# A fused network of attention, Fourier and state-space layers: the last attention's first scores in quads, the mixer kernels made earlier, two image norms computed as one

## What was changed

The scores of the first eight heads of the last attention are issued as two groups of four (`first_scores`), heads 8 and 9 after them, over six banks instead of three; the loop begins at pair 5. The matmuls and copies that make the mixer kernels move from behind the scores of L1's attention to the second group norm, and the two mixer matrices swap their buffers. The scale of L1's second image norm is computed from the variance of the first. The unread matmuls are placed otherwise.

```diff
+def score_bank(h):
+    return h % 6 if h < 2 * LAG else h % 3
...
-        mixer_matrix = ([fwd[:, c, :] for c in range(4)], [t[:, :] for t in (x2, x3, x4, x5)])
+        mixer_matrix = ([t[:, :] for t in (x2, x3, x4, x5)], [fwd[:, c, :] for c in range(4)])
...
             for n in range(2):
                 if n:
+                    sp.wait_ge(sem("attn_spec_ps"), 1)
+                else:
                     sp.wait_ge(sem("weighed"), B)
-                else:
-                    sp.wait_ge(sem("attn_spec_ps"), 1)
...
# GpSimd
-            for n in range(5):
+            inverse_root(aff[:, 4:5], aff[:, 9:10])
+            for n in range(4):
                 inverse_root(aff[:, 3:4], aff[:, 0:1])
...
# ScalarE: these lines stood after the q_ready copies, with bank 2
+            act.wait_ge(sem("kernel_ps"), 1)
+            for down in range(2):
+                for across in range(2):
+                    nc.scalar.copy(kernels[...], ps[0:2, 4, :]...).then_inc(sem("kernels"), 1)
             act.wait_ge(sem("pick_max"), 1)
...
# TensorE
                 ins.then_inc(sem("xnT_ps"), 1)
+            idle_early(6, 1)
             pe.wait_ge(sem("p0_in"), 16)
...
             rows_of_two(1)
+            idle_early(0, 2)
             for b in range(2):
                 scores0(b, b)
...
-            idle_early(1, 3)
+            pe.wait_ge(sem("kernel_w"), 1)
+            pe.wait_ge(sem("inv_in"), 16)
+            for c in range(4):
+                ins = mm(ps[0:2, 4, :], kernel_w[:, c, :], inv[:, c, :], start=(c == 0), stop=(c == 3))
+            ins.then_inc(sem("kernel_ps"), 1)
             pe.wait_ge(sem("tn_ready"), 1)
...
+            pe.wait_ge(sem("kernels"), 4)
             pe.wait_ge(sem("xtok_high"), 1)
...
# behind the scores of L1's attention
-            pe.wait_ge(sem("kernel_w"), 1)
-            pe.wait_ge(sem("inv_in"), 16)
-            for c in range(4):
-                ins = mm(ps[0:2, 2, :], kernel_w[:, c, :], inv[:, c, :], start=(c == 0), stop=(c == 3))
-            ins.then_inc(sem("kernel_ps"), 1)
...
-            keep_clock(3, 2)
-            keep_clock(3, 1, N)
+            keep_clock(3, 4)
             pe.wait_ge(sem("prob_ready"), 1)
...
             ins.then_inc(sem("g3_ps"), 1)
-            keep_clock(1, 8)
+            keep_clock(1, 3)
             pe.wait_ge(sem("lin_dve"), 1)
...
# TensorE, last attention
             pe.wait_ge(sem("keys_ready"), 1)
+            first_scores(range(0, 4))      # half 0 of all heads named, then half 1; heads 6 and up wait for max3
             keys(0, 1)
+            keep_clock(4, 1)
+            first_scores(range(4, 8))
+            pe.wait_ge(sem("zp_ready"), 1)
+            keep_clock(7, 1)
             pe.wait_ge(sem("zeroed"), 4)
-            for k in range(PAIRS + OUT3 - 7):
+            pe.wait_ge(sem("keys_ready"), 2)
+            turn_max(0)
+            first_scores(range(8, 2 * LAG))
+            pe.wait_ge(sem("zmax3"), 1)
+            keys(1, 0)
+            keep_clock(7, 1)
+            for k in range(LAG, PAIRS + OUT3 - 7):
...
+                            if k == LAG:
+                                pe.wait_ge(sem("max3"), 2 * LAG)
...
-                if k < LAG:
-                    keep_clock(5, 1)
-                elif k < WEIGHED3:
-                    if k == LAG:
-                        pe.wait_ge(sem("zp_ready"), 1)
+                if k < WEIGHED3:
                     keep_clock(7, 1, N)
...
# VectorE, ahead of attn_ps
+            link(V.tensor_tensor(aff[:, 7:8], col["attn_norm_g"], col["attn_norm_g"], ALU.mult))
+            link(V.tensor_tensor(aff[:, 8:9], col["attn_norm_g"], col["norm2_g"], ALU.mult))
+            link(V.tensor_scalar(aff[:, 7:8], aff[:, 7:8], EPS, None, ALU.add))
             dve.wait_ge(sem("attn_ps"), 1)
             link(V.tensor_tensor(norm[:, :], ps[:, 0, :], y1[:, :], ALU.add))
-            image_scale(norm[:, :], "attn_norm_g")
-            link(V.tensor_scalar(aff[:, 4:5], mv[:, 1:2], aff[:, 1:2], aff[:, 1:2], ALU.mult, ALU.mult))
-            inverse_root(V.tensor_scalar(aff[:, 3:4], aff[:, 4:5], EPS, None, ALU.add))
-            link(V.tensor_scalar(aff[:, 5:6], aff[:, 0:1], col["norm2_g"], aff[:, 1:2], ALU.mult, ALU.mult))
+            link(V.bn_stats(bn6[:, :], norm[:, :]))
+            link(V.bn_aggr(mv[:, :], bn6[:, :]))
+            V.tensor_scalar(aff[:, 4:5], mv[:, 1:2], aff[:, 7:8], EPS * EPS, ALU.mult, ALU.add).then_inc(sem("variance"), 1)
+            V.tensor_scalar(aff[:, 3:4], mv[:, 1:2], EPS, None, ALU.add).then_inc(sem("variance"), 1)
+            norms[0] += 1
+            dve.wait_ge(sem("inverse_root"), norms[0])
+            link(V.tensor_tensor(aff[:, 5:6], aff[:, 9:10], aff[:, 8:9], ALU.mult))
             link(V.tensor_scalar(aff[:, 6:7], mv[:, 0:1], aff[:, 5:6], col["norm2_b"], ALU.mult, ALU.subtract))
             V.tensor_scalar(m0[:, ::-1], norm[:, :], aff[:, 5:6], aff[:, 6:7], ALU.mult, ALU.subtract).then_inc(sem("m0_ready"), 1)
+            norms[0] += 1
+            dve.wait_ge(sem("inverse_root"), norms[0])
+            link(V.tensor_tensor(aff[:, 1:2], aff[:, 0:1], col["attn_norm_g"], ALU.mult))
```

More of the change, by code:

```diff
@@ L381, in build @@
         kernel_w, kernels = sb("kernel_w", P, 4, 2), sb("kernels", 2, 2 * IH, 2 * IW)
-        mixer_matrix = ([fwd[:, c, :] for c in range(4)], [t[:, :] for t in (x2, x3, x4, x5)])
-        bn6, mv, aff = sb("bn6", P, 6), sb("mv", P, 2), sb("aff", P, 7)
+        mixer_matrix = ([t[:, :] for t in (x2, x3, x4, x5)], [fwd[:, c, :] for c in range(4)])
+        bn6, mv, aff = sb("bn6", P, 6), sb("mv", P, 2), sb("aff", P, 10)
         zeo = tile2(0, 2 * PIX).rearrange("p (h a c) -> p h a c", a=2, c=C)
@@ L698, in _ @@
                 ins.then_inc(sem("w_ready"), 1)
+            act.wait_ge(sem("kernel_ps"), 1)
+            for down in range(2):
+                for across in range(2):
+                    nc.scalar.copy(kernels[:, down * IH:(down + 1) * IH, across * IW:(across + 1) * IW],
+                                   ps[0:2, 4, :].rearrange("p (h w) -> p h w", w=IW)).then_inc(sem("kernels"), 1)
             act.wait_ge(sem("pick_max"), 1)
@@ L722, in _ @@
                                      scale=float(QH * QW) ** -0.5).then_inc(sem("q_ready"), 1)
[L723 to L727, removed]
             act.wait_ge(sem("s1_less_max"), 1)
@@ L1195, in scores @@
                 q, r = h // 4, slice(32 * (h % 4), 32 * (h % 4) + 32)
-                return mm(ps[:, h % 3, t * N:(t + 1) * N], zr[r, q // 4 * N + t * P:q // 4 * N + (t + 1) * P], wq[r, q % 8, :],
+                return mm(ps[:, score_bank(h), t * N:(t + 1) * N], zr[r, q // 4 * N + t * P:q // 4 * N + (t + 1) * P], wq[r, q % 8, :],
                           start=True, stop=True, tile_position=(32 * (h % 4), 0))
@@ L1242, in _, with first_scores @@
             pe.wait_ge(sem("keys_ready"), 1)
+            def first_scores(heads):
+                for half in range(2):
+                    for h in heads:
+                        if half == 0 and h >= 6:
+                            pe.wait_ge(sem("max3"), h - 5)
+                        ins = scores(h, half)
+                        if half:
+                            ins.then_inc(sem("s3_ps"), 1)
+            first_scores(range(0, 4))
             keys(0, 1)
+            keep_clock(4, 1)
+            first_scores(range(4, 8))
+            pe.wait_ge(sem("zp_ready"), 1)
+            keep_clock(7, 1)
             pe.wait_ge(sem("zeroed"), 4)
-            for k in range(PAIRS + OUT3 - 7):
+            pe.wait_ge(sem("keys_ready"), 2)
[5 more added lines that the diff above has]
+            for k in range(LAG, PAIRS + OUT3 - 7):
                 a, s = 2 * k, 2 * (k - LAG)
@@ L1251, in _ @@
                     if plain:
-                        if half == 0 and k >= 2:
+                        if half == 0:
                             pe.wait_ge(sem("max3"), a - 2)
@@ L1266, in _ @@
                     if plain:
-                        if half == 0 and k >= 1:
+                        if half == 0:
                             pe.wait_ge(sem("max3"), a - 1)
@@ L1277, in _ @@
                             ins.then_inc(sem("st3_ps"), 1)
-                if k < LAG:
-                    keep_clock(5, 1)
-                elif k < WEIGHED3:
-                    if k == LAG:
-                        pe.wait_ge(sem("zp_ready"), 1)
+                if k < WEIGHED3:
                     keep_clock(7, 1, N)
-                if k % 2 and 0 <= (k - 3) // 2 < QUADS3:
-                    if k == 3:
-                        pe.wait_ge(sem("keys_ready"), 2)
+                if k % 2 and (k - 3) // 2 < QUADS3:
                     if k % 8 in (5, 7) and k // 8 + 1 < B:
@@ L1657, in row_max @@
                 dve.wait_ge(sem("s3_ps"), h + 1)
-                V.tensor_reduce(negm[:, h // 4 % 2, :, 32 * (h % 4)], ps[:, h % 3, :].rearrange("p (t n) -> p t n", t=2),
```

(1 more changed line is left out.)

## The program it belongs to

```python
x = x + L0_conv(_gn(x))          # attention over the 256 pixels of each of 8 images
x = x + L1_conv(_gn(x))          # Fourier heads, attention, projection, two Fourier mixers
t = _to_tokens(x)
t = t + L2_attn(_ln_t(t))        # linear attention
t = t + L2_ffn(_ln_t(t))         # causal spectral filters ("stu")
t = t + L3_attn(_ln_t(t))        # softmax attention, 16 heads x 8 images
t = t + L3_ffn(_ln_t(t))         # 8 experts, top 2
# inside L1_conv, after its attention:
attn = fno_layer(attn, proj_w, ..., (H, W))
attn = instance_norm(attn + tokens, attn_norm_g, attn_norm_b)
m = instance_norm(attn, norm2_g, norm2_b)
m = fno_layer(m, mixer_w1, ..., norm=(mixer_norm_g1, mixer_norm_b1), act=_gelu)
m = fno_layer(m, mixer_w2, ..., norm=(mixer_norm_g2, mixer_norm_b2))
out = instance_norm(m, mixer_out_g, mixer_out_b) + attn
# inside L3_attn:
att = softmax(q @ k.T);  out = att @ v
```

## Where the time went without the edit

| what | value |
|---|---|
| median of 3 runs | 387.5 us |
| profiled execution, its own time | 387.65 us |
| its span in the profile | 385.9 us |
| TensorE busy | 350.5 us (91%) |
| VectorE, ScalarE, GpSimd busy | 257.4 us (67%), 177.1 us (46%), 85.8 us (22%) |
| chain that ended last, by engine | PE 68%, DVE 14%, DMA 4%, POOL 4%, ACT 3%, SPq 3% |
| the same by line, first entries | L1196 18%, L1217 9%, L1169 8%, L1004 5%, L875 5%, DMA x<-mix_shifted 4% |
| granted TensorE clock, 40 slices of 9.6 us, in tenths | 9957999999999999999989999999999999999986 |

### One profiled run, no edit

How to read it: one execution, slowest core, us unless ns; L and a number is a source line. 1 busy time by engine, 2 the same in 40 slices (tenths; PEclk the granted TensorE clock), 3 DMA queues, 4 the chain that set the end, 5 groups by cost and what they waited for, 6 DMA issues and landing times.

```text
span 385.9 us, 7425 instructions
## 1 busy us (share of the span) xinstructions
PE 350.5 (91%) x3005; PEld 203.4 (53%) x3005; DVE 257.4 (67%) x509; ACT 177.1 (46%) x368; POOL 85.8 (22%) x166
## 2 busy tenths in 40 slices
PE   4689689999998999899999999999999999998890
PEld 2464345464464556446957465555555555553480
DVE  4785759997143482800052778989899898964867
ACT  2575339413464241000024076776767767665221
POOL 4874088007020010000000001112111121124306
PEclk9957999999999999999989999999999999999986
DMA  7900000000222000000000000000000000000000
GB/s 246 392 1 3 0 1 2 0 0 2 37 94 101 16 2 4 0 0 2 0 0 2 2 3 2 2 2 3 2 2 2 3 3 2 2 3 0 0 2 27
DMA packets 5045, 9.26 MB, mean 24 GB/s; under 512 B 2322, under 2 KB 2962, under 8 KB 4626
## 3 DMA queue, kind: packets, MB, share of 16 engines
q1 hardware_dynamic: 5012, 8.79, 6.4%
HBM read 8.51 MB, written 0.54 MB: 23 GB/s over the span
## 4 chain that ended last, share of the span: by engine, by line
PE 68%; DVE 14%; DMA 4%; POOL 4%; ACT 3%; SPq 3%; issue 2%; POOLq 0%; DVEq 0%; ACTq 0%
PE ps L1196 18%; PE ps L1217 9%; PE ps L1169 8%; PE ps L1004 5%; PE ps L875 5%; DMA x<-mix_shifted 4%; PE ps L1208 3%; SPq L455 3%; PE ps L1202 2%; PE ps L1190 2%; POOL arena L623 2%; PE ps L1054 1%; DVE wT L1428 1%; PE ps L1228 1%; ACT arena L744 1%
## 5 line engine op out<-in xcount | busy, mean ns | idle before, releaser
L1658 DVE TENSOR_REDUCE negm<-ps 128x2 f32<-128x512 f32 x128 | 85.7, 676 | 18.5 <-PE ps L1196 17.3
L800 ACT ACTIVATE probT<-ps 128x512 f32<-128x512 f32 x128 | 69.5, 594 | 39.8 <-PE ps L1202 39.8
L1202 PE MATMUL ps<-zmax,wq 32*128 32x256 f32 x512 | 75.7, 400 | 0.0
L1196 PE MATMUL ps<-wq,zr 32*128 32x256 f32 x512 | 75.4, 400 | 0.0
L1196 PEld LDWEIGHTS ps<-wq,zr 32*128 32x128 f32 x512 | 47.4, 184 | 27.6 <-DVE negm L1658 14.9
L875 PE MATMUL ps<-inv,pack_c 128*128 128x512 f32 (+2 forms) x112 | 50.3, 571 | 0.9 <-DVE stat L1397 0.9
L607 POOL TENSOR_TENSOR o<-raw,recipT 128x256 f32<-128x256 f32 x32 | 23.5, 735 | 122.2 <-DVE recipT L1680 101.7
L1202 PEld LDWEIGHTS ps<-zmax,wq 32*128 32x128 f32 x512 | 47.9, 184 | 2.2 <-issue 1.2
L1217 PE MATMUL ps<-probT,zp 128*32 128x256 f32 x512 | 40.5, 389 | 0.8 <-ACT raw L806 0.8
L875 PEld LDWEIGHTS ps<-inv,pack_c 128*128 128x128 f32 x112 | 19.7, 195 | 19.9 <-issue 17.8
L1169 PE MATMUL ps<-u,arena 128*128 128x512 f32 (+42 forms) x128 | 29.9, 395 | 0.3 <-DVE u L1636 0.3
(11 more groups left out here) (330 smaller groups left out, 586.5 us busy)
## 6 DMA issues: line engine op xcount, KB each, us to landing
pack_p<-in_p SPq DMA_DIRECT2D x1, 1372.5 KB, 10.8
fwd<-in_fwd SPq DMA_DIRECT2D x1, 1024.0 KB, 8.7
inv<-in_inv SPq DMA_DIRECT2D x1, 1024.0 KB, 13.2
fwd<-mix_shifted SPq DMA_DIRECT2D x4, 256.0 KB
x<-mix_shifted SPq DMA_DIRECT2D x4, 256.0 KB
kq_fwd<-in_kq_fwd SPq DMA_DIRECT2D x1, 768.0 KB, 6.5
mphi<-in_mphi SPq DMA_DIRECT2D x1, 512.0 KB, 11.4
pack_c<-in_c SPq DMA_DIRECT2D x1, 351.5 KB, 4.7
```

The lines of the kernel that those rows point to most:

```text
L800: nc.scalar.activation(probT3[:, h % 8, :], ps[:, 3 + h % 3, :], ACT.Exp, scale=float(C) ** -0.5).then_inc(sem("exp3"), 1)
L1196: return mm(ps[:, h % 3, t * N:(t + 1) * N], zr[r, q // 4 * N + t * P:q // 4 * N + (t + 1) * P], wq[r, q % 8, :], start=True, stop=True, t ...
L1202: return mm(ps[:, 3 + h % 3, c * N:(c + 1) * N], wq[r, q % 8, c * P:(c + 1) * P], zmax3[r, q % 2, :], start=True, stop=True, tile_position ...
L1658: V.tensor_reduce(negm[:, h // 4 % 2, :, 32 * (h % 4)], ps[:, h % 3, :].rearrange("p (t n) -> p t n", t=2), AX_X, ALU.max, negate=True).th ...
```

## On the chip

New time over old: 0.966, so faster.

The kernel after took 374.25 us (median of 4 runs, 373.7 to 375.26), the kernel before 387.31 us (median of 4, 386.91 to 387.88). The ratio is 0.966, 95% interval 0.964 to 0.969: faster by 13.1 us, where 10.9 had been forecast. The profiled execution after took 373.7 us with a span of 371.9 us, against 387.65 and 385.9 us; so the two traces differ by 14.0 us, 0.9 more than the medians.

What follows compares the result with a forecast made beforehand. TensorE was taken to bound nearly the whole kernel, with each touched place its own term: 1.9 + 1.2 + 1.0 + 0.1 + 3.4 + 2.8 + 0.5 = 10.9 us, less a little for new waits, giving 377.2 us, range 373.5 to 381.

Steps and rivals of the forecast that it cites:

- The kernel copies off ScalarE's path: Ahead of the exponential of L1's attention: moving four ScalarE copies away brings the weighing and all behind forward by 1.9 us.
- The waits for the matrices: At both mixers: matrices fetched from about 88 and 102 us on arrive early, saving 1.2 and 1.0 us.
- The merged norms: Before the first mixer: m0 ready some 1.3 us sooner, but TensorE's filter matmuls run until then; 0.1 us at most.
- The fillers: Ahead of the linear attention: with three instead of eight, VectorE's norm sets the start; 3.4 to 3.8 us, taken as 3.4.
- the danger in having too few fillers: Linear attention: fewer fillers let the clock fall to half, up to 14 us more, ending near 391 us; slower given 0.03.
- The last attention: At its head: quads feed VectorE without gaps, so maxima, one low part and one addition end near 219.0 us; 2.8 us.
- The early fillers: Before a half-clock stretch: two early fillers lie in idle time; whether they hold the clock up was unreadable, so 0.5 us.
- The 0.6 us that the forecast held back for new waits: Whole kernel: the sum of 10.9 us was lowered a little for new waits, giving 377.2 us.

## Looking back

### Why the prediction was right on the whole, and where it missed

The forecast was 377.2 us with a range of 373.5 to 381; the time was 374.25 us. The main cause of the measured outcome is that four stretches of the critical chain became shorter independently. By the traces of before and after these are 3.39 us at the fillers (unread matmuls) ahead of the linear attention, three instead of eight; 3.35 us at the head of the last attention; 2.45 us between the scores and the projection of L1's attention, where the kernel copies no longer stand ahead of the exponential; and 2.1 us (1.24 + 0.87) of waiting for the mixers' matrices. Each of the four, put alone into the kernel before, shortened its own stretch (by 2.6, 3.3, 2.5 and 2.1 us) and was faster by the medians (383.14, 384.06, 385.14 and 383.94 us against 387.95).

- **The kernel copies off ScalarE's path, forecast 1.9 us: right in cause, too small.** With the kernels made early alone, this stretch fell by 2.5 us. The exponential itself started 1.9 us sooner, as forecast. The term left out a second effect: VectorE's product of the probabilities took 1.27 us in all five traces where it ran at the old moment, beside GpSimd's 1.04 us operation on `fold_k`, and 0.57 to 0.65 us in the three where the kernels were made early. In all eight traces it ended 0.28 us after the end of the GpSimd TENSOR_TENSOR that it overlapped: that one was 1.04 us long and had begun 0.05 us before the product in the five, and was 0.63 to 0.64 us long and had begun 0.26 to 0.35 us before it in the three. VectorE's subtraction on the same tile, beside a GpSimd memset, took 0.42 to 0.43 us. So the product waited for GpSimd in every trace, 0.6 us less where it met the shorter operation. The Trainium skill, page "SBUF — State Buffer", section on the two separate sides of SBUF, says that VectorE and GpSimd hold a shared port pair in turn and that the loser blocks for the whole instruction; the common 0.28 us agree with that. No run took GpSimd's operation away, so the time is shown and the lock as its cause is argued.
- **The waits for the matrices, forecast 1.2 and 1.0 us: right.** Swapping the buffers alone removed both (1.21 and 0.92 us); making the kernels early alone removed neither, since the first fetch still had to wait until its old buffer (`fwd`) was free.
- **The merged norms, forecast 0.1 us at most: right in cause, somewhat small.** The merged norm reached m0, the input of the first mixer, 1.45 us sooner behind the projection's sum (3.14 instead of 4.59 us), but TensorE, with filter matmuls ahead in its queue, took up the transposes only 1.2 us after m0 was there. With the norms computed apart again in the kernel after, the first mixer started 0.33 us later in the trace; the medians, 375.44 against 374.25 us, are further apart, but of the 1.3 us between the profiled runs 1.2 lie ahead of this stage, in unchanged code.
- **The fillers, forecast 3.4 us: right in the trace compared (3.39 us), but the view of fillers was too simple.** A filler in front of real work has no fixed length. In three of the eight traces the granted clock fell to its lower level of 1.2 GHz right there: eight fillers then took 8.83 us instead of 7.13 (twice seen), three took 4.52 instead of 2.84. From the norm's first use to the next real matmuls that is 6.0 us with eight and 1.7 with three, against 4.3 and 0.9 at the upper level. So the cut also removes about half of what a fall costs; the forecast had looked for the danger in having too few fillers, but the fall came twice with eight fillers and once with three, and not in the kernel after, which has three.
- **The last attention, forecast 2.8 us: too small by 0.5 us.** From the first keys on it gained 3.35 us. The forecast added full durations for VectorE's work there: ten maxima 6.45 us, one low part of the tokens 0.48 and one addition 0.42, 7.35 us in all. In the trace of the kernel after that work took 6.80 us (200.97 to 207.77), because operations that follow each other at once overlap a little: four maxima in a row take 2.49 us, not 2.58, and the two others lengthen the row by 0.55 us, not 0.90. The rest is as argued. Four heads on four groups of rows take about as long as two: 16 passes in 1.15 to 1.27 us, where 8 took 1.13. By the Trainium skill, page "TensorEngine Tiling (Array Packing)", section "Key Properties", tiles work independently and in parallel; the trace agrees. The loop that follows is bound by TensorE and kept all of it (135.40 against 135.42 us).
- **The early fillers (three unread matmuls at two places), forecast 0.5 us: nothing alone, open in the kernel after.** Alone they gave nothing (387.41 against 387.34 us). The profiled runs of before and after differ by 2.1 us ahead of L1's attention, but this stretch varies by 1.6 us between profiles in which its code is the same (88.79 against 87.14 us): the mean of the five without these fillers is 87.85 us, that of the three with them 87.17 us, and the two groups overlap. The eight come in the order in which the granted clock rose at the start (at 11.06 to 14.04 us), and in the three with these fillers that rise lies ahead of the first of them.

The 0.6 us that the forecast held back for new waits did not show as a loss: the one new wait seen, 0.33 us for VectorE's norm behind the fillers, is already inside the 3.39 us. The sum of the forecast, 10.9 us, was short of the 13.1 us measured mainly by the product beside GpSimd (0.6), the head of the last attention (0.5), the norms (0.2), and a part of the start that the runs can't assign.

### What to carry to other kernels

Ask of every filler which instruction stands behind it in the same queue and when that one's input is there: fillers that outlast the wait are paid in full, and more when the clock is low. Fillers that end before that input is there cost nothing even when they are stretched. A fetch that waits for a buffer isn't helped by making its data sooner; give it a buffer that is free sooner. A shortened chain in front of a busy engine is worth only what that engine's queue leaves: here 1.45 us of an earlier norm became 0.33.

### What the runs showed of the hardware

**The same code at the start took 1.6 us more or less from run to run.** The first maxima of L1's attention stood at 88.79, 88.72, 87.30, 87.14 and 87.28 us in the five profiles without the early fillers, and at 86.66, 87.00 and 87.84 us in the three with them. In the profiles with 87.30, 86.66 and 87.84 us the kernel matmuls stand in this stretch too; in the others its code differs at most by the early fillers. The first of it is at the sixteen transposes of the first attention. Timeline of the kernel before:

```profile
8.14 3.76 PE L855 MATMUL ps<-x,pack_c 128*128 128x512 f32 x4
11.88 3.00 PE L883 MATMUL ps<-pack_c,arena 128*128 128x128 f32 x16
```

Of the kernel before with the buffers swapped, the same instructions:

```profile
8.13 3.76 PE L855 MATMUL ps<-x,pack_c 128*128 128x512 f32 x4
11.88 2.17 PE L883 MATMUL ps<-pack_c,arena 128*128 128x128 f32 x16
```

Both follow the same work and the same starts, and one took 0.8 us longer, at a granted clock given as 1.00 in both. A pass of the unread matmul took about 0.9 us at this point and 0.43 us later, so the 1.00 can't be read as the upper level here. The traces hold no record of the clock before the rise, and the view then gives 1.00. The first record begins at 14.04 us in the kernel before, and its transposes come 0.21 us apart until then and 0.11 us apart from then on; with the buffers swapped it begins at 11.82 us, and all sixteen come 0.11 us apart or a little more. Over all eight traces this rise of the clock lies at 11.06, 11.34, 11.82, 11.87, 12.21, 12.86, 14.03 and 14.04 us, and the first maxima of L1's attention come in the same order: 86.66, 87.00, 87.14, 87.28, 87.30, 87.84, 88.72 and 88.79 us. The Trainium skill, page "TensorE: Matmul & The Clock Gate", Part 1, says that how many matmuls run at the lower rate at a kernel's start differs between runs of one kernel; the 3.00 against 2.17 us agree.

The rest of the spread is in the half-clock stretch of the first attention: in windows of 4 us the granted clock from 20 us on was 0.61, 0.50, 0.50, 0.68 before and 0.74, 0.68, 0.50, 0.96 with the buffers swapped.

**A fall of the clock costs what it stretches, less the wait that it fills.** With the early fillers alone, a lead of 1.8 us ahead of L1's attention ended in eight fillers stretched by 1.7 us, with real work waiting behind them. Between 185 and 199 us the clock fell for 3.4 us in five of the eight traces, also over unread matmuls, but there the next real work waits for a norm of VectorE. The unread matmuls there, without the fall (in the kernel with three fillers put alone) and with it (in the kernel before):

```profile
191.39 5.32 PE L875 MATMUL ps<-inv,pack_c 128*128 128x512 f32 x12
```

```profile
196.09 6.45 PE L875 MATMUL ps<-inv,pack_c 128*128 128x512 f32 x12
```

The 1.1 us by which they are longer went into a wait that shrank from 1.42 to 0.32 us. The real transposes just ahead of them took 1.13 us instead of 0.75, and that stayed. From the linear attention's first small matmuls to the first keys it took 62.22 us in the three traces without the fall and 62.41 to 62.59 in the five with it.

**Medians of parts in few runs don't add up by themselves.** Parts timed in few runs should be compared by stretches of their traces as well as by their medians: here the medians of the four parts alone add up to 15.5 us (2.8 + 4.0 + 4.8 + 3.9), more than the whole change gave, and their own stretches to 10.5 (2.5 + 2.1 + 2.6 + 3.3). A part of the 15.5 is the yardstick: the kernel before had 387.95 us beside these four, and 387.31 and 387.34 beside the other runs. Against 387.31 us the four add up to 13.0 us.
